# Row 0's queries loaded ahead of the second store, and row 1's loads issued behind rows 5 to 7

**Profiler page.** The page is one execution under the profiler, slowest core; times in us unless marked ns, Lnnn a source line. Parts: engine busy times, 40 slices in busy tenths (PEclk is TensorE's granted clock), DMA queues, the critical chain, the costliest instruction groups (busy, mean ns, idle before and its releaser), DMA issues. The chain is left out here.

```text
span 967.6 us, 18408 instructions
## 1 busy us (share of the span) xinstructions
PE 755.0 (78%) x5462; PEld 503.4 (52%) x5462; DVE 642.8 (66%) x1580; ACT 482.2 (50%) x999; POOL 415.9 (43%) x526
## 2 busy tenths in 40 slices
PE   5888778886348579989888888898788878999600
PEld 3655555555235334444444445453438778999600
DVE  4789998998147557677776777676513556557753
ACT  3564555553134336565655465546444444556533
POOL 1244433344302222335354445444223666676764
PEclk9999999999579769999999999889869998999855
DMA  1001011100265521234343332310150222225331
GB/s 44 17 28 39 18 38 38 39 17 34 92 188 179 193 79 60 72 84 127 91 125 108 81 102 77 111 32 25 53 149 23 72 66 61 82 65 150 116 114 44
DMA packets 80719, 75.76 MB, mean 78 GB/s; under 512 B 15687, under 2 KB 65203, under 8 KB 80622
## 3 DMA queue, kind: packets, MB, share of 16 engines
q1 hardware_dynamic: 74934, 62.45, 22.7%
q0 software_dynamic: 4608, 8.60, 2.6%
q10 hardware_dynamic: 1080, 3.54, 1.1%
HBM read 44.49 MB, written 25.25 MB: 72 GB/s over the span
## 5 line engine op out<-in xcount | busy, mean ns | idle before, releaser
L1538 ACT ACTIVATE pb<-psB 128x512 f32<-128x512 f32 (+1 forms) x352 | 191.8, 559 | 178.2 <-PE psB L2033 133.8
L1675 DVE TENSOR_REDUCE mx<-psB 128x1 f32<-128x384 f32 (+3 forms) x352 | 210.2, 635 | 93.5 <-PE psB L2013 74.1
L2033 PE MATMUL psB<-qx,kx 75*128 75x256 bf16 (+3 forms) x512 | 134.9, 319 | 21.9 <-DMA qx<-mparts 15.4
L2011 PE MATMUL psB<-kx,qx 72*128 72x384 bf16 (+3 forms) x512 | 137.8, 316 | 13.3 <-DMA kx<-k_parts 11.1
L1495 POOL TENSOR_SCALAR_AFFINE_SELECT pb<-pb 128x512 f32<-128x512 f32 x112 | 70.9, 637 | 148.9 <-ACT pb L1538 148.1
L2158 PE MATMUL psB<-hT_e,w1t 128*128 128x128 f32 x624 | 89.8, 290 | 19.8 <-issue 5.8
L2052 PE MATMUL psB<-pb,vx 128*32 128x512 f32 (+3 forms) x1024 | 104.8, 485 | 0.5 <-POOL pb L1495 0.5
L2013 PE MATMUL psB<-hide,ident 128*128 128x128 bf16 x512 | 104.2, 229 | 0.0
L1464 POOL DMA_INDIRECT results<-y_e,hin x78 | 79.7, 1021 | 46.9 <-issue 23.6
L2033 PEld LDWEIGHTS psB<-qx,kx 75*128 75x128 bf16 x512 | 47.0, 103 | 96.2 <-ACT pb L1538 49.4
L2158 PEld LDWEIGHTS psB<-hT_e,w1t 128*128 128x128 f32 x624 | 81.2, 203 | 23.2 <-issue 14.7
(11 more groups left out here) (238 smaller groups left out, 1354.6 us busy)
## 6 DMA issues: line engine op xcount, KB each, us to landing
qx<-q_parts SPq DMA_DIRECT2D x84, 96.0 KB
kx<-k_parts SPq DMA_DIRECT2D x72, 96.0 KB
hin<-slots SPq DMA_DIRECT2D x78, 65.0 KB
ys<-results SPq DMA_DIRECT2D x16, 256.0 KB
q_parts<-qpart SPq DMA_DIRECT2D x8, 384.0 KB, 3.8
k_parts<-kpart SPq DMA_DIRECT2D x8, 384.0 KB, 4.1
kx<-k_parts ACTq DMA_DIRECT2D x24, 96.0 KB
xin<-in_L_attn_X SPq DMA_DIRECT2D x8, 256.0 KB
```

What stands on the lines that cost most here:

```text
L1538: nc.scalar.activation(pb[step % PBUF][:, h0:h0 + heads, 0:width], src, ACT.Exp).then_inc(exp_ready, 2 if u == NEXP - 1 else 1)
L1675: nc.vector.tensor_reduce(mx[:, h0:h0 + heads, qt], ps[:, S_BANK + u % banks, 0:heads * width].rearrange("p (h n) -> p h n", n=width), AX. ...
L2011: nc.tensor.matmul(out, qx[q][0:QK_ROWS, h0 + j, qt * P:(qt + 1) * P], kx[q][0:QK_ROWS, h0 + j, 0:width], start=True, stop=False)
L2033: ins = nc.tensor.matmul(out, kx[q][0:MAX_ROWS, 4 * g + h0 + j, kt * P:(kt + 1) * P], qx[q][0:MAX_ROWS, 4 * g + h0 + j, kt * P:SEQ], start ...
```

**Old kernel.**

| what | us |
|---|---|
| time, median of 3 runs (lowest to highest) | 972.06 (970.77 to 974.64) |
| the profiled execution's own time | 969.33 |
| its span | 967.6 |
| TensorE (PE) busy | 755.0 (78%) |
| VectorE (DVE) busy | 642.8 (66%) |
| ScalarE (ACT) busy | 482.2 (50%) |
| GpSimd (POOL) busy | 415.9 (43%) |

**Computes.**

```python
qkv = x @ w_qkv
q, k, v = jnp.split(qkv, 3, axis=-1)
to_heads = lambda t: t.reshape(b, s, H, hd).transpose(0, 2, 1, 3)
q, k, v = (to_heads(q), to_heads(k), to_heads(v))
scores = jnp.einsum('bhqd,bhkd->bhqk', q, k) / jnp.sqrt(jnp.float32(hd))
scores = jnp.where(causal, scores, jnp.finfo(scores.dtype).min)
attn = jax.nn.softmax(scores, axis=-1)
o = jnp.einsum('bhqk,bhkd->bhqd', attn, v)
```

**Patch.** On SyncE all twelve query loads of row 0 are issued right behind the wait for the first row's store, ahead of the second row's store; before, the loads of groups 2 and 3 stood behind that store and behind two loads of x1. The load of x1's row 5 moves from ahead of that wait to behind the second store, with rows 6 and 7. On ScalarE the four load groups of row 1, which were issued behind rows 3, 4, 5 and 6, are issued behind rows 5, 6 and 7, and the last right after the loop. PARTS is 3, GROUPS is 4, BATCH is 8 and X1_RING is 5.

```diff
             store_qkv(0)
-            load_x1(X1_RING)
             sp.wait_ge(qkv_stored[0], 48)
-            for g in range(2):
+            for g in range(GROUPS):
                 for s in range(PARTS):
                     load_q(sp, 0, 0, g, s)
             store_qkv(1)
-            for b in range(X1_RING + 1, BATCH):
+            for b in range(X1_RING, BATCH):
                 load_x1(b)
-            for g in range(2, GROUPS):
-                for s in range(PARTS):
-                    load_q(sp, 0, 0, g, s)
             load_v(sp, 0, 0)
```

```diff
                 if b == 1:
                     act.wait_ge(qkv_stored[0], 48)
                     first_keys(0)
-                if 3 <= b < 3 + GROUPS:
+                if b >= 5:
                     act.wait_ge(qkv_stored[1], 48)
-                    load_group(act, 0, 1, b - 3)
+                    load_group(act, 0, 1, b - 5)
+            load_group(act, 0, 1, GROUPS - 1)
             act.wait_ge(route_consts, CONSTS)
```

**Forecast.** TensorE was taken as mostly fed, losing time in two holes that transfers cause. The terms 8.3 + 1 - 2.5 gave about 7 us less: 965.0 us, between 957 and 972, with chance 0.70 for faster.

**Outcome.** New time over old: 1.006, so slower.

| | before | after |
|---|---|---|
| time, median us (lowest to highest) | 965.84 (954.54 to 980.08), 42 runs | 968.85 (960.79 to 986.03), 42 runs |
| ratio to before, 95% interval | | 1.006, 1.0037 to 1.0083 |
| profiled execution, us | 969.33 | 979.02 |
| TensorE's first scores for row 0's exponentials, us into the span | 345.57 | 346.94 |

The change made the kernel slower by about 0.6%, where 0.7% faster was forecast.

A forecast was written before the change was run, and what follows sets the result against it.

The forecast's parts named there:

- The wait for row 3's store: Second layer: ScalarE stands 10.6 us before row 6 may overwrite its ring buffer; closing TensorE's hole behind it returns 8.3 us.
- slow projections: Projections behind TensorE's second hole, one taking 2.07 us against 1.10 us before it; about 1 us more to be won.
- TensorE's hole: Second of two holes, 8.33 us, as TensorE is fed by ScalarE's copy, which waits for row 3's store; expected to close.
- The reordered loads of SyncE: First hole, 11.1 us: row 0's later queries compete with its first keys instead of second store and x1; 0, give or take 3.
- The charge for the end of the stage: Two groups of row 1 go out at the stage's end, beside the store of the maxima; charged 2.5 us.
- The strongest miss: Maxima queue behind row 7's store and two load groups, first hole grows 3 us: about 973 us, no gain; no own chance.

**Why the prediction was wrong.**

**Main cause.** The change bought 11.0 us and lost 12.3 us at the end of the same stage. With row 1's loads issued behind rows 5 to 7, its key loads shared three transfer engines with row 7's store and with the store of row 0's maxima behind it, which the first exponentials need. TensorE finished the maxima at 329.5 instead of 340.5 us and then waited 17.1 us for that store instead of 4.8 us, so that the first scores came at 346.9 instead of 345.6 us. When the last two of the four groups were issued after the exponentials had begun, the wait fell to 6.7 us and the first scores came at 338.4 us. The time was then 0.9959 of the kernel before's (0.9915 to 1.0004), where the whole change gave 1.006 (1.0037 to 1.0083).

**The wait for row 3's store: right, with one term too small.** The prediction said that ScalarE's 10.6 us, and TensorE's 8.3 us behind them, would go once row 1's loads no longer ran beside that store, with 1 us more from slow projections: 9.3 us. The wait has no line any more, and with ScalarE's half of the change alone 0.7 us of it is left. The maxima were done 11.0 us sooner: TensorE's hole went from 8.33 to 0.99 us, and its work from there to its last matmul ahead of the maxima took 5.6 us (320.37 to 325.92) instead of 8.1 us (328.88 to 336.93), 2.5 us less where 1 was expected. The rest, 1.2 us, was won ahead of the hole.

**The reordered loads of SyncE: right within its bounds.** They were taken as 0 give or take 3 us. The wait for the first keys went from 11.1 to 11.8 us with the whole change, and to 13.3 us with SyncE's half alone, where the time was level (ratio 1.0019, 0.9959 to 1.0079).

**The charge for the end of the stage: the step that failed.** The prediction charged 2.5 us for two more groups of loads there; it measured 12.3 us (17.1 - 4.8). The charge came from ScalarE's time to issue a group, 3.5 us, and from the wait for the maxima as it stood, and from nothing on how long the transfers take. The issues cost nothing: ScalarE was done at 334.3 us and idle for 13 us before its first exponential. The transfers cost it all. A key load moves 96 KB, but writes each key row three times from one source with a leading repeat of 3, and about three engines serve it. For the ten microseconds after 335.5 us about three packets were in flight, and 78 GB/s moved, 0.50 of 0.70 MB for ScalarE's loads. The six key loads of two groups are 590 KB, by estimate 7.6 us at that rate, and leaving these two groups out of the end of the stage brought the first scores 8.6 us forward (346.9 to 338.4 us). The trace of the kernel before had shown the same plateau. After row 1's last group there, from 335 to 338 us, its window reads:

```profile
335.00:338.00 3.00, 2.12 (x14) 0.72 (x12) 2.84 (x6) 1.26 (x3) 0.02 (x1) 1.00 0.19 76
```

a fifth of the engines busy at 76 GB/s (the last two columns). It ended before the maxima were stored from 342.0 us on, and so cost nothing. Moving the loads later and the maxima earlier made the two meet.

**That it is the three engines.** The store of the maxima is 192 packets of 256 bytes. Counted from the packets' times, it ended in two parts, in us:

| kernel | first 156 packets ended by | last 36 ended from, to | last 1024-byte packet of row 7's store ended |
|---|---|---|---|
| before | 344.56 | 344.57, 344.69 | 342.97 |
| after | 336.77 | 345.42, 346.11 | 345.27 |
| after, last two groups loaded behind the first exponentials | 335.63 | 336.66, 337.51 | 336.68 |
| after, all of row 1's key loads cut into their three copies | 339.37 | 339.39, 340.15 | 337.89 |

The 36 are three sixteenths, as many as three of sixteen engines carry of a store that is spread evenly. In the kernel after they come 8.6 us behind the others, when the key loads and row 7's store have drained. With the key loads cut there is no such gap, the wait was 7.0 us, and ScalarE's loads kept 8.7 engines busy where they had kept 2.2. That wait is not the cut's alone, as the cut loads took ScalarE longer to issue and the last group went out behind the store of the maxima. With only the last two groups cut the wait was 13.2 us and the plateau of 76 GB/s remained, for 4 us at least; the likely reason is that the earlier groups' keys were still uncut. The Trainium skill, page "DMA: Bandwidth & Descriptors", section "Rules for kernel authors", says that an outermost dimension of c copies with zero stride confines a transfer to at most c engines; this case's trace agrees, with three packets in flight. The same page, section "Why a DMA increments its semaphore by 16 and not by 1", says that transfers issued by SyncE and ScalarE take the lowest-numbered engines, by which all these loads would meet on the same three; no run here shows the engines' numbers.

**The strongest miss was named, and given too little weight.** The prediction said that the maxima might queue behind row 7's store and two groups of loads and give all back, with the wait for row 0's first keys 3 us longer. The end of the stage went that way: the last 36 packets of the maxima moved right behind row 7's store, which the loads had stretched to 345.3 us. The loads are what made it long, since with two groups moved away and that store in place the wait was 6.7 us. The wait for the first keys grew by 0.7 us only.

**What is not explained.** The stage itself lost 1.15 us in one trace of the change and 2.8 us in another, counted from its first matmul to the first scores. The measured loss is larger, 0.6% (0.37 to 0.83%) at first and 0.4% (0.08 to 0.77%) on another chip. In both traces of the change rows 1 to 4 of the attention took 197 and 203 us at a mean granted clock of 0.91 and 0.89, against 189 us at 0.96 before, with the same instructions. That is where the rest lies in these executions. But with the last two groups loaded later these rows took 185.6 us at 0.96, the clock there differs between executions of one program, and no run shows that the change lowers it.

**What to carry to other kernels.**

When loads are moved, price the time in which the transfers drain and not the time to issue them: read the window behind a like transfer in the trace for its share of the engines and its GB/s, and where that is a plateau at a fraction of the engines, find the access pattern that makes it. A small store or load on the critical path must not be issued while such a backlog stands; move the bulky loads behind the point that needs the small one. A gap of TensorE that closes early in a stage is a gain only as far as the next wait for a transfer comes forward with it.

**What the runs showed of the hardware.**

While loads of 96 KB drained, each with a source that repeats three times, 76 to 78 GB/s moved in all, some 25 GB/s for each of three engines, and the other thirteen were all but idle. A 48 KB store from another engine's queue, issued from 331.1 to 335.9 us, was waited for until 346.9 us: 156 of its 192 packets had ended by 336.8 us, and the last 36 moved from 345.4 us on, when the loads and an earlier store of the same queue had drained. With all such loads cut into their copies, ScalarE's queue alone kept 8.7 engines busy from 339 to 341 us, and 222 GB/s moved during the wait.
